# Two LayerNorm deviations on ScalarE with Ln and Exp, and head sums split by lag groups, in a three-layer decoder block

## The chip, the cores and the metric

The kernel runs on all 8 cores of one Trainium2 chip. Every core runs the same program on its own tokens, and no core sends anything to another. The metric is the time of one execution in device microseconds, taken from the slowest core. Below, TensorE is the matmul engine (PE in the rows, PEld its weight loads), VectorE is DVE, ScalarE is ACT, GpSimd is POOL, and SyncE (SP) issues the DMAs.

## The reference

There are 4 sequences of 256 tokens with 256 channels. Three residual layers follow one another, each behind a LayerNorm without weights:

```python
def _layernorm(x, axis=-1, eps=1e-05):
    m = jnp.mean(x, axis=axis, keepdims=True)
    v = jnp.var(x, axis=axis, keepdims=True)
    return (x - m) / jnp.sqrt(v + eps)

x = x + ssm(_layernorm(x), ...)                    # layer 1: state-space layer along the sequence
x = x + experts(_layernorm(x), token_ids, ctx)     # layer 2: y = (silu(h Wg[e]) * (h Wu[e])) Wd[e], e by token id
x = x + ffn(_layernorm(x), ...)                    # layer 3: linear attention over the 4 sequences
```

In the third layer the attention runs over the axis of length 4 (the batch), for each of the 256 positions and 16 heads: a causal sum with 8 dimensions per head, a routing by the sign of a projection, and a normalisation of each head's output:

```python
    qk = jnp.einsum('bhld,bhmd->bhlm', q_exp, k_exp) * HDK ** (-0.5)
    qk = qk * jnp.tril(jnp.ones((l, l), dtype=qk.dtype))       # l = 4
    o = jnp.einsum('bhlm,bhmd->bhld', qk, v)
    o = (o - mean(o)) / jnp.sqrt(var(o) + EPS)
    out = (jax.nn.silu(g) * o.reshape(b, l, d)) @ Wout
```

A query at place l sees the keys at l, l-1, ... down to 0. The distance is called the lag below: there are 4 pairs of lag 0, 3 of lag 1, 2 of lag 2 and 1 of lag 3, together 10.

## The kernel before

Each core owns 32 positions of all 4 sequences, 128 tokens, one per partition. For the first layer it also works on the tokens ahead of its own. For the second and third layer it works on its 128 tokens alone. Everything is float32. The code is written out engine by engine: one function per engine holds its instructions in the order in which they run, and semaphores (`wait_ge`, `then_inc`) are all that ties the engines together. No scheduler moves anything. All loads are issued on SyncE at the start, and the only DMA near the end stores the output.

**First layer.** The deviations of its LayerNorm are made on ScalarE in `deviation(b)`: an Ln with the epsilon as bias, then an Exp with scale -0.5, on two columns (lines 613 and 615). ScalarE holds one set of function tables at a time. The set with Ln and Exp is loaded at the start (line 601), the set with Silu at line 677, and the Ln and Exp set once more at line 772, for the head normalisation of the third layer.

**Second and third LayerNorm.** `normalise` on VectorE takes statistics (`st2`, `st3`, line 1078), aggregates them to mean and variance (`mv2`, `mv3`, line 1080) and adds the epsilon (`ve2`, `ve3`, line 1082). GpSimd then raises that column to the power -0.5 (`rs2` at line 888, `rs3` at line 890), and VectorE makes `h2` or `h3` (line 1084). TensorE transposes the result (lines 536 and 559).

**Second layer.** TensorE multiplies by the four experts (line 545), ScalarE makes `sg` by Silu (line 748), VectorE products and masks, TensorE the way back (line 551) into bank 3 of PSUM, on which the third LayerNorm reads.

**Third layer.** ScalarE scales one half of the transposed tokens (`acc3`, line 751), VectorE the other (line 1104), and VectorE adds the previous sequence's tokens in two taps (line 1108). ScalarE makes `xc3` by Silu, half by half (line 755), and TensorE projects (`project3`, line 566): first `w_delta` for the routing, then queries and keys, values, gate. VectorE works out the routing, the rotated keys `k_same` with their routing factor and the query `q`, and then four products `prod`, one per lag (line 1149), 320 columns in all: 10 pairs of 32 positions. TensorE sums them by head with two matmuls of 320 columns, one for each half of the value channels (`heads_m`, line 586), into banks 2 and 1. VectorE multiplies each half by the values (`pv`, line 1156), adds the lags up (line 1161), and ScalarE, TensorE, GpSimd and VectorE finish with the head normalisation, the gate and the last projection.

`keep_warm(n)` (line 348) issues n matmuls of a constant tile into bank 6, whose result nobody reads, so that TensorE is busy where it would wait. Their counts stand in one line of constants (`WARM_NORM` ahead of the transposes of both LayerNorms, `WARM_ROUTE` ahead of the first projection, `WARM_VALUES` ahead of and behind the head sums). A float32 matmul shows as two records in the trace.

Of the kernel before, what the change touches and what calls it, by code (L numbers as in the profile page):

```python
# [5 lines left out]
ALU = mybir.AluOpType  # L6
ACT = mybir.ActivationFunctionType
# [9 lines left out]
P = 128  # L17
B, L, D = 4, 256, 256
SMALL = 42
OWN = L // NCORES  # L20
# [3 lines left out]
KD = D // P  # L24
# [11 lines left out]
EPS = 1e-5  # L36
# [15 lines left out]
UNIT_BANKS = (6, 7, 2)  # L52


WARM_START, WARM_GATE, WARM_NORM, WARM_MASK, WARM_ROUTE, WARM_VALUES, WARM_HEADS = (11, 2, 2, 2), (2, 1), 8, 2, 6, (2, 4), (1, 2)


PAIR_AT = [sum(B - d for d in range(lag)) for lag in range(B)]
NPAIR = sum(B - d for d in range(B))
# [41 lines left out]
def decoder_layer(nc, t, out):  # L101
    ctx = ExitStack()
    with ctx:
# [6 lines left out]
        def sems(names):  # L110
            return (sem(name) for name in names.split())

        PS = ctx.enter_context(nc.psum_tensor("PS", [P, 8, 512], F32))
# [10 lines left out]
        heads_m = sb("heads_m", KD + 1, P)  # L124
# [10 lines left out]
        mhalf, eps_col, one_col, before_own = sb("mhalf", C), sb("eps_col", 1), sb("one_col", 1), sb("before_own", P)  # L135
# [18 lines left out]
        yzT, x1 = sb("yzT", MZ, P), sb("x1", D)  # L154
# [3 lines left out]
        st2, mv2, rs2, h2 = sb("st2", 6), sb("mv2", 2), sb("rs2", 1), sb("h2", D)  # L158
        ve2, hm, sg, p, pm, x2 = sb("ve2", 1), sb("hm", E, KD, P), sb("sg", KD, P), sb("p", KD, P), sb("pm", E, KD, P), \
# [3 lines left out]
        st3, mv3, ve3, rs3, h3 = sb("st3", 6), sb("mv3", 2), sb("ve3", 1), sb("rs3", 1), sb("h3", D)  # L163
# [6 lines left out]
        q, k, k_same, prod = sb("q", P), sb("k", P), sb("k_same", NPAIR, OWN), sb("prod", NPAIR, OWN)  # L170
        v, g, pv, o_sq, dev, inv_dev = sb("v", KD, NPAIR * OWN), sb("g", KD, P), sb("pv", KD, NPAIR * OWN), sb("o_sq", KD, P), \
# [26 lines left out]
        yzT_ps, yzT_sb, w_out_ready, o1_ps, x1_ready = sems("yzT_ps yzT_sb w_out_ready o1_ps x1_ready")  # L198
        ge_ready, mask_ready, ln2, rs2_ready, h2_ready, h2T_ps, hm_ready, up_ps, sg_ready, p_ready, pm_ready, \
            y2_ps, x2_ready = sems("ge_ready mask_ready ln2 rs2_ready h2_ready h2T_ps hm_ready up_ps sg_ready p_ready "  # L200
                                   "pm_ready y2_ps x2_ready")
        prep3, w3_ready, ln3, rs3_ready, h3_ready, h3T_ps, now3, now3_dve, conv3, xc3_ready, pr_ps = sems(
            "prep3 w3_ready ln3 rs3_ready h3_ready h3T_ps now3 now3_dve conv3 xc3_ready pr_ps")
# [11 lines left out]
        TOK_BANKS = (4, 0)  # L215
        YZT_BANKS = (5, 0)
        X2_BANK, K_BANK, O3_BANK = 3, 2, 7
        WEIGHT_BANKS, VAR_BANKS = (2, 1), (4, 0)
        WARM_BANK = UNIT_BANKS[0]
        OWN_TILE = B * (OWN + HALO)  # L220

# [18 lines left out]
        def by_batch(ap):  # L240
            return ap.rearrange("p (b t) -> p b t", b=B)
# [11 lines left out]
        def pairs(ap, lag):  # L253
            return ap[:, PAIR_AT[lag]:PAIR_AT[lag] + B - lag, :]
# [45 lines left out]
        def _(pe):  # L300
# [41 lines left out]

            pe.wait_ge(before_own_set, 2)

            def keep_warm(n):

                for _ in range(n):
                    pe.matmul(PS[:, WARM_BANK, 0:P], before_own[:, :], before_own[:, :], start=True, stop=True)  # L348

            keep_warm(WARM_START[0])  # L350

# [136 lines left out]
            for kd in range(KD):  # L488
                mm = pe.matmul(PS[:, Z_BANK, :], hT_own[:, kd, :], w_z[:, kd, :], start=(kd == 0), stop=(kd == KD - 1))  # L489
            mm.then_inc(z_ps, 1)  # L490
            pe.wait_ge(xc_own_ready, 2)
            for m in range(MZ):
                mm = pe.transpose(PS[:, 4, m * P:(m + 1) * P], xc_own[:, m, :], ident[:, :])
# [26 lines left out]
            for i in range(2):  # L520
                keep_warm(WARM_GATE[i])
                pe.wait_ge(yz_ready, i + 1)
                for m in range(2 * i, 2 * i + 2):
                    mm = pe.transpose(PS[:, YZT_BANKS[i], m % 2 * P:(m % 2 + 1) * P], yz[:, m * P:(m + 1) * P], ident[:, :])
                mm.then_inc(yzT_ps, 1)
            pe.wait_ge(w_out_ready, MZ)
            for m in range(MZ):
                pe.wait_ge(yzT_sb, m // 2 + 1)
                mm = pe.matmul(PS[:, 3, 0:D], yzT[:, m, :], w_out[:, m, :], start=(m == 0), stop=(m == MZ - 1))  # L529
# [5 lines left out]
            for kd in range(KD):  # L535
                mm = pe.transpose(PS[:, 0, kd * P:(kd + 1) * P], h2[:, kd * P:(kd + 1) * P], ident[:, :])
# [11 lines left out]
            for m in range(KD):  # L548
                for e in range(E):
                    pe.wait_ge(pm_ready, m * (E // 2) + e // 2 + 1)  # L550
                    mm = pe.matmul(PS[:, X2_BANK, 0:D], pm[:, e, m, :], experts_w[:, e, m, :],  # L551
                                   start=False, stop=(m == KD - 1 and e == E - 1))
# [28 lines left out]


            pe.wait_ge(in_heads, 32)
            pe.wait_ge(prod_ready, 1)
            for vd in range(KD):
                pe.matmul(PS[:, WEIGHT_BANKS[vd], 0:NPAIR * OWN], heads_m[:, vd, :], prod[:, :, :].rearrange("p n t -> p (n t)"),
                          start=True, stop=True).then_inc(weights_ps, 1)
            keep_warm(WARM_VALUES[1])
            for kd in range(KD):
                pe.wait_ge(sq3_ready, kd + 1)  # L590
                pe.matmul(PS[:, VAR_BANKS[kd], 0:P], heads_m[:, KD, :], o_sq[:, kd, :], start=True, stop=True)\
                  .then_inc(var_ps, 1)
                keep_warm(WARM_HEADS[kd])
            for kd in range(KD):
                pe.wait_ge(og_ready, kd + 1)
                mm = pe.matmul(PS[:, O3_BANK, 0:D], og[:, kd, :], w_out3[:, kd, :], start=(kd == 0), stop=(kd == KD - 1))  # L596
# [3 lines left out]
        def _(act):  # L600
# [142 lines left out]
                   .then_inc(yzT_sb, 1)  # L743
            squares(1)

            for m in range(KD):
                act.wait_ge(up_ps, m + 1)
                act.activation(sg[:, m, :], PS[:, 1 + m, 0:P], ACT.Silu).then_inc(sg_ready, 1)  # L748

            act.wait_ge(h3T_ps, 1)  # L750
            act.activation(acc3[:, 0, :, :], by_batch(PS[:, 4, 0:P]), ACT.Identity, scale=conv3_w[:, 0, 1:2])\
# [34 lines left out]
        def _(pool):  # L786
# [97 lines left out]

            pool.wait_ge(ms_ready, 1)
            pool.tensor_tensor(rms[:, :], ms[:, 0:1], mhalf[:, 0:1], ALU.pow).then_inc(rms_ready, 1)
            pool.wait_ge(ln2, 3)
            pool.tensor_tensor(rs2[:, :], ve2[:, :], mhalf[:, 0:1], ALU.pow).then_inc(rs2_ready, 1)
            pool.wait_ge(ln3, 3)
            pool.tensor_tensor(rs3[:, :], ve3[:, :], mhalf[:, 0:1], ALU.pow).then_inc(rs3_ready, 1)  # L890

            pool.wait_ge(in_small, 16)
            pool.wait_ge(q_sb, 1)
# [10 lines left out]
        def _(dve):  # L904
# [168 lines left out]
            dve.scalar_tensor_tensor(x1[:, :], PS[:, 3, 0:D], rms[:, :], x_own[:, :], ALU.mult, ALU.add)\  # L1073
               .then_inc(x1_ready, 1)

            def normalise(x, x_in, stat, mean_var, var_eps, ln, rstd, rstd_done, h, done):
                dve.wait_ge(x_in, 1)
                dve.bn_stats(stat[:, :], x).then_inc(ln, 1)
                dve.wait_ge(ln, 1)
                dve.bn_aggr(mean_var[:, :], stat[:, :]).then_inc(ln, 1)  # L1080
                dve.wait_ge(ln, 2)
                dve.tensor_scalar(var_eps[:, :], mean_var[:, 1:2], EPS, None, ALU.add).then_inc(ln, 1)  # L1082
                dve.wait_ge(rstd_done, 1)
                dve.tensor_scalar(h[:, :], x, mean_var[:, 0:1], rstd[:, :], ALU.subtract, ALU.mult)\
                   .then_inc(done, 1)


            normalise(x1[:, :], x1_ready, st2, mv2, ve2, ln2, rs2, rs2_ready, h2, h2_ready)
            dve.wait_ge(mask_ready, 1)
            dve.wait_ge(h2T_ps, 1)  # L1090
            for e in range(E):
# [2 lines left out]
            for m in range(KD):  # L1094
# [3 lines left out]
                for i in range(2):  # L1098
                    es = slice(i * E // 2, (i + 1) * E // 2)
                    dve.tensor_tensor(pm[:, es, m, :], p[:, m, :].unsqueeze(1).broadcast_to([P, E // 2, P]),  # L1100
                                      mask[:, es, :], ALU.mult).then_inc(pm_ready, 1)
            normalise(PS[:, X2_BANK, 0:D], y2_ps, st3, mv3, ve3, ln3, rs3, rs3_ready, h3, h3_ready)
            dve.wait_ge(h3T_ps, 1)
            dve.tensor_scalar(acc3[:, 1, :, :], by_batch(PS[:, 5, 0:P]), conv3_w[:, 1, 1:2], None, ALU.mult)\
               .then_inc(now3_dve, 1)
# [38 lines left out]
            dve.wait_ge(route, 4 + B)  # L1144
            dve.tensor_tensor(q[:, :], q[:, :], score[:, :], ALU.mult).then_inc(rotated, 1)
            dve.wait_ge(rotated, 4)
            for lag in range(B):
                keys = pairs(k_same, lag) if lag else by_batch(k[:, :])
                ins = dve.tensor_tensor(pairs(prod, lag), by_batch(q[:, :])[:, lag:, :], keys, ALU.mult)
            ins.then_inc(prod_ready, 1)  # L1150


            dve.wait_ge(v_sb, B)
            for kd in range(KD):
                dve.wait_ge(weights_ps, kd + 1)
                dve.tensor_tensor(pv[:, kd, :], PS[:, WEIGHT_BANKS[kd], 0:NPAIR * OWN], v[:, kd, :], ALU.mult)\
                   .then_inc(summed, 1)
            for lag in range(1, B):
                at, n = PAIR_AT[lag] * OWN, (B - lag) * OWN
# [71 lines left out]
```

## Time and profile before

| | us |
|---|---|
| median of 3 runs | 84.07 |
| lowest and highest of them | 83.54, 84.54 |
| the profiled execution | 83.56 |
| its span, slowest core (core 2) | 81.8 |
| spans of the 8 cores | 81.1 to 81.8 |
| mean granted TensorE clock of the cores | 0.993 to 1.000 of full |

The time of an execution is longer than the span by what lies ahead of the first and behind the last instruction. The profile numbers everything in microseconds from the span's start. The second LayerNorm lies at 53 to 55, the second layer at 56 to 64, the third LayerNorm at 64 to 66, the third layer from there to the end at about 79.5, and the store of the output after that.

### The profile page before, as it was taken

The numbers are of one execution on the slowest core, as the hardware profiler recorded it, in microseconds if no ns is written. First come the engines' busy times: TensorE is split into PE (matmuls) and PEld (weight loads), VectorE is DVE, ScalarE is ACT, GpSimd is POOL, SyncE is SP. The second block draws the span as 40 slices with busy tenths as digits, with TensorE's granted clock in tenths as the row PEclk, the third lists the DMA queues.
The fourth block names the chain that finished last, engine by engine and source line by source line (L and its number), as shares of the span: only waits on it lengthen the run. The fifth ranks groups of instructions, "written<-read, shape, count | busy, mean of one in ns | idle before, by whom it ended". The sixth has DMA issues, their size and how long they took to land.

```text
span 81.8 us, 1427 instructions; the slowest of 8 cores (81.1 to 81.8 us)
## 1 busy us (share of the span) xinstructions
PE 73.5 (90%) x510; PEld 53.8 (66%) x510; DVE 57.1 (70%) x146; ACT 37.1 (45%) x91; POOL 36.0 (44%) x59
## 2 busy tenths in 40 slices
PE   3998989999999999999999999968999989986660
PEld 3996978395485545635645547956998979965520
DVE  1164978879999969999999995267261465958130
ACT  6024477396679996636094405300110035490710
POOL 2001012398298399999999598520000200500400
PEclk9999999999999999999999999999999999999999
DMA  1978999999981000000000000000000000000001
GB/s 28 257 159 207 308 353 323 327 322 329 333 306 51 0 4 0 0 0 0 0 0 0 0 4 0 8 0 0 0 0 0 0 0 8 0 0 0 0 0 64
DMA packets 3463, 6.93 MB, mean 85 GB/s; under 512 B 512, under 2 KB 1664, under 8 KB 3328
## 3 DMA queue, kind: packets, MB, share of 16 engines
q1 hardware_dynamic: 3456, 6.84, 27.1%
q8 instruction: 4, 0.07, 0.3%
q14 instruction: 3, 0.02, 0.1%
HBM read 6.71 MB, written 0.13 MB: 84 GB/s over the span
## 4 chain that ended last, share of the span: by engine, by line
PE 52%; DVE 31%; ACT 6%; issue 6%; POOL 1%; DVEq 0%; ACTq 0%
DVE xc L958 10%; PE PS L348 8%; PE PS L379 6%; PE PS L545 5%; PE PS L358 4%; PE PS L551 4%; DVE past_src L1010 4%; PE PS L367 4%; PE PS L310 3%; PE PS L479 3%; PE PS L320 2%; PE PS L529 2%; PE PS L489 2%; PE PS L596 2%; PE PS L391 2%
## 5 line engine op out<-in xcount | busy, mean ns | idle before, releaser
L958 DVE SCALAR_TENSOR_TENSOR xc<-PS,small,xc 128x446 f32<-128x446 f32 (+2 forms) x30 | 19.1, 674 | 1.2 <-ACT xc L606 0.8
L348 PE MATMUL PS<-before_own 128*128 128x128 f32 x102 | 16.2, 310 | 1.4 <-DVE before_own L906 1.3
L348 PEld LDWEIGHTS PS<-before_own 128*128 128x128 f32 x102 | 15.0, 222 | 2.2 <-DVE before_own L906 1.3
L379 PE MATMUL PS<-hT,w_x 128*128 128x448 f32 x32 | 13.4, 546 | 0.0
L379 PEld LDWEIGHTS PS<-hT,w_x 128*128 128x128 f32 x32 | 5.6, 190 | 4.0 <-issue 3.4
L660 ACT ACTIVATE xc<-xc 128x448 f32<-128x448 f32 x10 | 5.5, 576 | 5.9 <-DVE xc L958 5.9
L606 ACT ACTIVATE xc<-PS,small 128x448 f32<-128x448 f32 x10 | 6.3, 626 | 1.6 <-PE PS L379 1.2
L794 POOL COPY hT_own<-hT 128x64 f32<-128x64 f32 x4 | 0.9, 236 | 12.3 <-ACT hT L619 12.3
L857 POOL TENSOR_TENSOR src<-xsd,ex_slot 128x512 f32<-128x512 f32 x6 | 6.3, 1090 | 0.0
L468 PEld LDWEIGHTS PS<-ident_sb,xc 128*128 128x128 f32 (+1 forms) x32 | 3.5, 134 | 3.2 <-issue 2.7
L452 PE MATMUL PS<-src,cbm 128*128 128x512 f32 x12 | 5.5, 593 | 0.0
L1010 DVE TENSOR_TENSOR past_src<-PS,w_past 128x512 f32<-128x512 f32 x8 | 5.3, 682 | 0.0
L468 PE MATMUL PS<-ident_sb,xc 128*128 128x128 f32 (+1 forms) x32 | 4.9, 279 | 0.3 <-ACT xc L660 0.2
L890 POOL TENSOR_TENSOR rs<-ve,mhalf 128x1 f32<-128x1 f32 x1 | 0.5, 547 | 9.8 <-DVE ve L1082 9.8
L949 DVE SCALAR_TENSOR_TENSOR xc_own<-PS,small,xc_own 128x128 f32<-128x128 f32 x18 | 4.8, 335 | 0.0
L912 DVE BATCH_NORM_STATS2 st<-x_all 128x6 f32<-128x256 f32 x8 | 3.0, 414 | 2.6 <-DMA x_all<-in_packed 2.6
L748 ACT ACTIVATE sg<-PS 128x128 f32<-128x128 f32 x2 | 0.6, 277 | 8.3 <-PE PS L545 8.3
L358 PE MATMUL PS<-hT,w_x 128*128 128x224 f32 x16 | 3.7, 362 | 0.7 <-ACT hT L619 0.7
L545 PEld LDWEIGHTS PS<-hm,experts_w 128*128 128x128 f32 x32 | 3.6, 192 | 0.6 <-issue 0.6
L545 PE MATMUL PS<-hm,experts_w 128*128 128x128 f32 x32 | 3.8, 278 | 0.2 <-DVE hm L1092 0.2
L619 ACT ACTIVATE hT<-PS 128x512 f32<-128x512 f32 x4 | 2.3, 596 | 3.1 <-PE PS L310 3.1
L551 PE MATMUL PS<-experts_w,pm 128*128 128x256 f32 x16 | 3.6, 380 | 0.0
(176 smaller groups left out, 139.4 us busy)
## 6 DMA issues: line engine op xcount, KB each, us to landing
x_all<-in_packed SPq DMA_DIRECT2D x4, 256.0 KB, 4.8
experts_w<-in_packed SPq DMA_DIRECT2D x1, 1024.0 KB, 12.3
w_x<-in_packed SPq DMA_DIRECT2D x1, 512.0 KB, 7.2
w_z<-in_packed SPq DMA_DIRECT2D x1, 512.0 KB, 7.6
w_out_sb<-in_packed SPq DMA_DIRECT2D x1, 512.0 KB, 9.9
w_qk<-in_packed SPq DMA_DIRECT2D x1, 512.0 KB, 11.7
cb_m<-in_packed SPq DMA_DIRECT2D x1, 448.0 KB, 8.6
rows<-in_packed SPq DMA_DIRECT2D x1, 288.0 KB, 7.7
```

The costliest lines, as they stand in the source:

```text
L348: pe.matmul(PS[:, WARM_BANK, 0:P], before_own[:, :], before_own[:, :], start=True, stop=True)
L358: mm = pe.matmul(unit_psum(n)[:, b, :], w_x[:, M_AT[m], kd, :], hT[:, kd, b, 0:PAST], start=(kd == 0), stop=(kd == KD - 1))
L379: mm = pe.matmul(unit_psum(n), w_x[:, M_AT[m], kd, :], hT[:, kd, 2 * pair:2 * pair + 2, 0:PAST], start=(kd == 0), stop=(kd == KD - 1))
L452: mm = pe.matmul(PS[:, LEVEL_BANKS[lv], :], cbm[:, s, :], src[:, s, :] if s < NS else xsd[:, :], start=(s == mine[0]), stop=(s == mine[-1]))
L468: mm = pe.transpose(tok_psum(n, c)[:, i * P:(i + 1) * P], xc[:, m, 2 * pair + i, c * P:c * P + ROWS[c]], ident[:, :])
L545: mm = pe.matmul(PS[:, 1 + m, 0:P], experts_w[:, e, kd, m * P:(m + 1) * P], hm[:, e, kd, :], start=(e == 0 and kd == 0), stop=(e == E - 1 ...
L551: mm = pe.matmul(PS[:, X2_BANK, 0:D], pm[:, e, m, :], experts_w[:, e, m, :], start=False, stop=(m == KD - 1 and e == E - 1))
L606: act.activation(xc[:, m, 2 * pair:2 * pair + 2, :], unit_psum(n), ACT.Identity, scale=conv_w[:, m, HALO:TAPS]).then_inc(past_taps[0], 1)
L660: act.activation(mine, mine, ACT.Silu).then_inc(xc_ready, 1)
L857: pool.tensor_tensor(heads(src[:, s, :]), heads(xsd[:, :]), over_head(ex_slot[:, s, :]), ALU.mult)\
L958: dve.scalar_tensor_tensor(mine[:, :, tap:], unit_psum(n)[:, :, 0:PAST - tap], conv_w[:, m, HALO - tap:TAPS - tap], mine[:, :, tap:], ALU. ...
L1010: dve.tensor_tensor(past_src[:, pair, :, :, m * P:(m + 1) * P].rearrange("p c b (h d) -> p (c b) h d", d=PH), PS[:, TOK_BANKS[n % 2], :].r ...
```

## The change

**Deviations.** A function `layer_deviation` on ScalarE makes Ln and Exp of one column for the second and the third LayerNorm. VectorE's addition of the epsilon and GpSimd's two powers are gone. Since Silu stands between, four table loads are written ahead of and behind the two places.

**Head sums.** The products of lag 0 now signal by themselves, and the products of lags 1 to 3 as a second group. TensorE sums each group by head for both halves of the value channels: two matmuls of 128 columns into banks 1 and 2, then two of 192 columns into banks 5 and 6. VectorE multiplies by the values group by group, both halves in one instruction, in place of half by half.

**Keep-warm matmuls.** One less ahead of each of the two LayerNorms' transposes (8 to 7), one less ahead of the head sums (2 to 1); those behind the head sums go to bank 3, since bank 6 is in use.

```diff
-WARM_START, WARM_GATE, WARM_NORM, WARM_MASK, WARM_ROUTE, WARM_VALUES, WARM_HEADS = (11, 2, 2, 2), (2, 1), 8, 2, 6, (2, 4), (1, 2)
+WARM_START, WARM_GATE, WARM_NORM, WARM_MASK, WARM_ROUTE, WARM_VALUES, WARM_HEADS = (11, 2, 2, 2), (2, 1), 7, 2, 6, (1, 4), (1, 2)
-        WEIGHT_BANKS, VAR_BANKS = (2, 1), (4, 0)
+        WEIGHT_BANKS, VAR_BANKS = (1, 5), (4, 0)
...
-            pe.wait_ge(prod_ready, 1)
-            for vd in range(KD):
-                pe.matmul(PS[:, WEIGHT_BANKS[vd], 0:NPAIR * OWN], heads_m[:, vd, :], prod[:, :, :].rearrange("p n t -> p (n t)"),
-                          start=True, stop=True).then_inc(weights_ps, 1)
-            keep_warm(WARM_VALUES[1])
+            for part, pairs_of in enumerate((slice(0, B), slice(B, NPAIR))):
+                pe.wait_ge(prod_ready, part + 1)
+                for vd in range(KD):
+                    mm = pe.matmul(PS[:, WEIGHT_BANKS[part] + vd, pairs_of.start * OWN:pairs_of.stop * OWN], heads_m[:, vd, :],
+                                   prod[:, pairs_of, :].rearrange("p n t -> p (n t)"), start=True, stop=True)
+                mm.then_inc(weights_ps, 1)
+            keep_warm(WARM_VALUES[1], X2_BANK)
...
+            def layer_deviation(ln, mean_var, log, rstd, rstd_done):
+                act.wait_ge(ln, 2)
+                act.activation(log[:, :], mean_var[:, 1:2], ACT.Ln, bias=eps_col[:, :]).then_inc(ln, 1)
+                act.wait_ge(ln, 3)
+                act.activation(rstd[:, :], log[:, :], ACT.Exp, scale=-0.5).then_inc(rstd_done, 1)
+
+            act.preload_act_table_set("natural_log_exp_and_others")
+            layer_deviation(ln2, mv2, ve2, rs2, rs2_ready)
+            act.preload_act_table_set("silu_and_others")
             for m in range(KD):
                 act.wait_ge(up_ps, m + 1)
                 act.activation(sg[:, m, :], PS[:, 1 + m, 0:P], ACT.Silu).then_inc(sg_ready, 1)
+            act.preload_act_table_set("natural_log_exp_and_others")
+            layer_deviation(ln3, mv3, ve3, rs3, rs3_ready)
+            act.preload_act_table_set("silu_and_others")
...
-            pool.wait_ge(ln2, 3)
-            pool.tensor_tensor(rs2[:, :], ve2[:, :], mhalf[:, 0:1], ALU.pow).then_inc(rs2_ready, 1)
-            pool.wait_ge(ln3, 3)
-            pool.tensor_tensor(rs3[:, :], ve3[:, :], mhalf[:, 0:1], ALU.pow).then_inc(rs3_ready, 1)
...
-                dve.tensor_scalar(var_eps[:, :], mean_var[:, 1:2], EPS, None, ALU.add).then_inc(ln, 1)
...
-            for lag in range(B):
-                keys = pairs(k_same, lag) if lag else by_batch(k[:, :])
-                ins = dve.tensor_tensor(pairs(prod, lag), by_batch(q[:, :])[:, lag:, :], keys, ALU.mult)
+            dve.tensor_tensor(pairs(prod, 0), by_batch(q[:, :]), by_batch(k[:, :]), ALU.mult).then_inc(prod_ready, 1)
+            for lag in range(1, B):
+                ins = dve.tensor_tensor(pairs(prod, lag), by_batch(q[:, :])[:, lag:, :], pairs(k_same, lag), ALU.mult)
             ins.then_inc(prod_ready, 1)
...
-            for kd in range(KD):
-                dve.wait_ge(weights_ps, kd + 1)
-                dve.tensor_tensor(pv[:, kd, :], PS[:, WEIGHT_BANKS[kd], 0:NPAIR * OWN], v[:, kd, :], ALU.mult)\
+            for part, cols in enumerate((slice(0, P), slice(P, NPAIR * OWN))):
+                dve.wait_ge(weights_ps, part + 1)
+                dve.tensor_tensor(pv[:, :, cols], PS[:, WEIGHT_BANKS[part]:WEIGHT_BANKS[part] + KD, cols], v[:, :, cols], ALU.mult)\
                    .then_inc(summed, 1)
```

What stands in a row on ScalarE from the end of the first layer (`yzT`, `yz_sq`) to the start of the third (`acc3`, `xc3`), before:

```order
L741 ACTIVATE yzT<-PS 128x256 x2
L735 ACTIVATE yz_sq,ms<-yz 128x256
L748 ACTIVATE sg<-PS 128x128 x2
L751 ACTIVATE acc3<-PS,small 128x128
L755 ACTIVATE xc3<-acc3 128x128 x2
```

and after, up to `acc3`:

```order
L743 ACTIVATE yzT<-PS 128x256 x2
L737 ACTIVATE yz_sq,ms<-yz 128x256
L755 ACT_TABLE_LOAD
L751 ACTIVATE ve2<-mv2,eps_col 128x1
L753 ACTIVATE rs2<-ve2 128x1
L757 ACT_TABLE_LOAD
L760 ACTIVATE sg<-PS 128x128 x2
L761 ACT_TABLE_LOAD
L751 ACTIVATE ve3<-mv3,eps_col 128x1
L753 ACTIVATE rs3<-ve3 128x1
L763 ACT_TABLE_LOAD
L766 ACTIVATE acc3<-PS,small 128x128
```

Each Ln and Exp pair (of `mv2` into `rs2`, of `mv3` into `rs3`) stands between a load of its own set and a load of the Silu set, and the fourth load stands directly ahead of `acc3`.

On TensorE from the projection of the gate to the first head normalisation, before:

```order
L566 MATMUL PS<-xc3,w_v 128x128 x4
L566 MATMUL PS<-xc3,w_g 128x128 x4
L348 MATMUL PS<-before_own 128x128 x2
L586 MATMUL PS<-prod,heads_m 128x320 x2
L348 MATMUL PS<-before_own 128x128 x4
L591 MATMUL PS<-o_sq,heads_m 128x128
```

and after:

```order
L566 MATMUL PS<-xc3,w_v 128x128 x4
L566 MATMUL PS<-xc3,w_g 128x128 x4
L348 MATMUL PS<-before_own 128x128
L587 MATMUL PS<-prod,heads_m 128x128 x2
L587 MATMUL PS<-prod,heads_m 128x192 x2
L348 MATMUL PS<-before_own 128x128 x4
L593 MATMUL PS<-o_sq,heads_m 128x128
```

One keep-warm matmul is left ahead of the head sums, and the two of 320 columns have become two of 128 and two of 192. On VectorE four products and the values stand in the same order as before, with other shapes (`pv` twice 128x320 before, 128x2x128 and 128x2x192 after).

## Rows read from the trace of the kernel before

**Rows 1.** The page: busy time by engine, and granted TensorE clock in 40 slices.

```profile
PE 73.5 (90%) x510; PEld 53.8 (66%) x510; DVE 57.1 (70%) x146; ACT 37.1 (45%) x91; POOL 36.0 (44%) x59
...
PEclk9999999999999999999999999999999999999999
```

**Rows 2.** The chain at the second LayerNorm: start us, us, what.

```profile
53.84 0.19 DVE mv L1080
...
54.29 0.56 POOL rs L888
...
54.88 0.42 DVE h L1084
```

**Rows 3.** The chain at the third LayerNorm.

```profile
64.23 0.19 DVE mv L1080
...
65.27 0.55 DVE h L1084
...
66.31 1.34 PE PS L348 x12
```

**Rows 4.** The chain at the head sums.

```profile
71.95 0.71 DVE prod L1149 x4
...
72.79 0.79 PE PS L586 x2
...
73.67 0.97 DVE pv L1156 x2
```

**Rows 5.** Timeline, first layer: start us, us, engine, line, operation, idle before.

```profile
4.63 0.18 DVE L915 BATCH_NORM_AGGREGATE mv<-st 128x2 f32<-128x6 f32 x1
4.91 0.29 ACT L613 ACTIVATE ve<-mv,eps_col 128x2 f32<-128x2 f32 x1 [2.91 <-DVE mv L915]
...
5.24 0.20 ACT L615 ACTIVATE rs<-ve 128x2 f32<-128x2 f32 x1
...
5.47 0.41 DVE L921 TENSOR_SCALAR x_all<-x_all,mv,rs 128x256 f32<-128x256 f32 x1 [0.66 <-ACT rs L615]
```

**Rows 6.** Timeline from the third LayerNorm's transposes to the first projection.

```profile
66.34 0.37 ACT L751 ACTIVATE acc<-PS,small 128x128 f32<-128x128 f32 x1 [5.76 <-PE PS L559]
66.34 0.35 DVE L1104 TENSOR_SCALAR acc<-PS,small 128x128 f32<-128x128 f32 x1 [0.53 <-PE PS L559]
66.73 0.54 DVE L1108 SCALAR_TENSOR_TENSOR acc<-PS,small,acc 128x96 f32<-128x96 f32 x2
67.08 0.54 ACT L755 ACTIVATE xc<-acc 128x128 f32<-128x128 f32 x2 [0.37 <-DVE acc L1108]
...
67.53 0.68 PE L566 MATMUL PS<-xc,w_delta 128*128 128x128 f32 x4
```

**Rows 7.** Timeline of ScalarE around one table load, and before the second LayerNorm.

```profile
24.38 1.28 ACT L677 ACT_TABLE_LOAD   x1
25.68 0.94 ACT L681 ACTIVATE xc_own<-xc_own 128x384 f32<-128x384 f32 x2
...
51.56 0.19 ACT L735 ACTIVATION_READ_ACCUMULATOR yz_sq<-yz 128x1 f32 x1
```

**Rows 8.** Single lines: count, duration ns min/median/max, first and last start us.

```profile
L748 ACT ACTIVATE sg<-PS x2: 277/277/277, 58.5 to 60.3; 128x128 f32<-128x128 f32 x2
...
L566 PE MATMUL PS<-xc,w_delta x4: 275/276/349, 67.5 to 67.9; 128*128 128x128 f32 x4
...
L586 PE MATMUL PS<-prod,heads_m x4: 433/433/507, 72.8 to 73.7; 128*128 128x320 f32 x4
...
L1001 DVE TENSOR_TENSOR terms<-PS,level_scale x2: 681/682/682, 45.1 to 46.3; 128x512 f32<-128x512 f32 x2
```

**Rows 9.** Timeline of TensorE and VectorE at the head sums.

```profile
71.88 0.71 PE L348 MATMUL PS<-before_own 128*128 128x128 f32 x4
71.95 0.29 DVE L1149 TENSOR_TENSOR prod<-q,k 128x128 f32<-128x128 f32 x1
...
72.79 1.32 PE L586 MATMUL PS<-prod,heads_m 128*128 128x320 f32 x4 [0.20 <-DVE prod L1149]
```

More of the change, by code:

```diff
@@ L343, in _, with keep_warm @@
             pe.wait_ge(before_own_set, 2)
-            def keep_warm(n):
+            def keep_warm(n, bank=WARM_BANK):
                 for _ in range(n):
-                    pe.matmul(PS[:, WARM_BANK, 0:P], before_own[:, :], before_own[:, :], start=True, stop=True)
+                    pe.matmul(PS[:, bank, 0:P], before_own[:, :], before_own[:, :], start=True, stop=True)
             keep_warm(WARM_START[0])
@@ L592, in _ @@
                   .then_inc(var_ps, 1)
-                keep_warm(WARM_HEADS[kd])
+                keep_warm(WARM_HEADS[kd], X2_BANK)
             for kd in range(KD):
@@ L1074, in _, with normalise @@
                .then_inc(x1_ready, 1)
-            def normalise(x, x_in, stat, mean_var, var_eps, ln, rstd, rstd_done, h, done):
+            def normalise(x, x_in, stat, mean_var, ln, rstd, rstd_done, h, done):
                 dve.wait_ge(x_in, 1)
@@ L1085, in normalise @@
                    .then_inc(done, 1)
-            normalise(x1[:, :], x1_ready, st2, mv2, ve2, ln2, rs2, rs2_ready, h2, h2_ready)
+            normalise(x1[:, :], x1_ready, st2, mv2, ln2, rs2, rs2_ready, h2, h2_ready)
             dve.wait_ge(mask_ready, 1)
@@ L1101, in _ @@
                                       mask[:, es, :], ALU.mult).then_inc(pm_ready, 1)
-            normalise(PS[:, X2_BANK, 0:D], y2_ps, st3, mv3, ve3, ln3, rs3, rs3_ready, h3, h3_ready)
+            normalise(PS[:, X2_BANK, 0:D], y2_ps, st3, mv3, ln3, rs3, rs3_ready, h3, h3_ready)
             dve.wait_ge(h3T_ps, 1)
```

## The prediction

> **What bounds the kernel now.** I read the page first: TensorE is busy 90% of the span, at nine tenths or more of the full granted clock in all 40 slices [rows 1]. That share says little about this change, because many of those matmuls only keep TensorE busy between stages. I therefore followed the chain of waits through the three places that the diff touches. What to see there: the chain runs through one short instruction after another on different engines, with nothing else in the way, so a shorter step there ends the run earlier by its own length.
>
> At the second LayerNorm the aggregate starts at 53.84 and ends at 54.03; VectorE's `h` starts only at 54.88 [rows 2]. At the third the same stretch is 64.23 + 0.19 = 64.42 to 65.27 [rows 3]. Each is 0.85 us, the larger part GpSimd's power of one column (0.56). At the head sums the chain waits for all four products (71.95 to 72.66), then for the first pair of matmul records (72.79 to 73.58), then for both value products (73.67 to 74.64) [rows 4].
>
> **The deviations.** Removed from each chain: the addition on VectorE, the power on GpSimd and their two hand-overs. Added: Ln and Exp on ScalarE. The first layer of this kernel already does just that, on two columns: aggregate 4.63 to 4.81, Ln 4.91 to 5.20, Exp 5.24 to 5.44, VectorE's next step 5.47 [rows 5]. From the end of the aggregate to VectorE's start that is 5.47 - 4.81 = 0.66. So each LayerNorm goes from 0.85 to 0.66, and I take 0.20 saved at each, 0.40 together. Bounds: one column instead of two could make Ln no longer than Exp (0.20), so 0.57 and 0.28 saved; if both took the 0.37 of ScalarE's 128-column step with an operand per partition [rows 6], the stretch would be 0.10 + 0.37 + 0.04 + 0.37 + 0.03 = 0.91, and 0.06 lost. The two-column row is the same instruction in the same order, hence 0.66. No DMA and no queue is passed by this move; GpSimd's next step after the two powers waits for `q_act` of the third layer anyway, so it gains nothing there.
>
> **The four table loads.** One takes 1.28: the load at 24.38 ends at 25.66, and the next activation starts at 25.68 [rows 7]. Each of the four sits in front of a step on ScalarE's queue, so each needs cover:
> - The first stands behind the sum of squares, which ends at 51.56 + 0.19 = 51.75 [rows 7]. It ends near 53.05, and Ln is due at 54.03 + 0.10 = 54.13: cover 1.1.
> - The second follows the first Exp (about 54.66) and ends near 55.95; the first `sg` is due at 58.5 less 0.2 [rows 8]: cover over 2.
> - The third follows the second `sg` (60.3 + 0.28 = 60.6) and ends near 61.9; Ln is due at 64.5: cover over 2.
> - The fourth has none to spare. The second Exp ends near 64.42 + 0.10 + 0.29 + 0.04 + 0.20 = 65.05, the load at 66.35. ScalarE's `acc3` starts at 66.34 now [rows 6] and would be wanted 0.20 sooner, at 66.14. It is late by 0.22 and ends near 66.36 + 0.37 = 66.73. Who waits: VectorE's second tap, which is also held by VectorE's own two steps (66.34 to 66.69, then the first of two taps that last from 66.73 to 67.27, so about 67.0 now and 66.8 after). So the tap slips by 0.05 at most. Behind it stands the second `xc3`, done at 67.62 now. TensorE's first projection starts at 67.53 behind twelve keep-warm records, and it reads that half only with its third record, at about 67.8. That leaves 0.1. I cost the fourth load at nothing, with the keep-warm run as the cover; without the cover it costs 0.05, and if the tap does not overlap as I read it, 0.22.
>
> **A rule against this.** The row shows 0.02 between the end of a load and the activation behind it [rows 7]. The Trainium skill (ScalarE: Activation LUTs, section What ACT_TABLE_LOAD costs) states about 1283 ns for the load and about 1380 ns of drain beside it, 2.66 us for every switch. By that figure the fourth load would be some 1.4 us later than by the row and would be a loss; the length of the load agrees with the trace, the drain is not seen behind the load at 24.38, and so the sum goes by the row.
>
> **The split head sums.** Removed: the wait for the products of lags 1 to 3 before TensorE starts. The first product ends at 71.95 + 0.29 = 72.24 [rows 9], not 72.66. With the same 0.14 to TensorE (72.65 to 72.79 now), the first part starts at 72.38; the one keep-warm matmul that is left starts at 71.88 as the two do now, and half of their 0.71 is over by then [rows 9]. Four records of 128 columns last 0.68 in the first projection [rows 6], one of them 0.275 [rows 8], so they are (0.68 - 0.275) / 3 = 0.135 apart. Four of 320 columns last 1.32 [rows 9] and one of them 0.433 [rows 8], so 0.30 apart. By columns, 192 are 0.19 apart and 0.33 long. First part: 72.38 to 73.06. Second part: first record near 72.92 (its products are there since 72.66 + 0.14 = 72.80), the fourth at 72.92 + 3 x 0.19 = 73.49, end 73.82. Now it ends at 72.79 + 1.32 = 74.11.
>
> VectorE's first product (256 elements) starts near 73.15 and is done before 73.7, since two products of 320 take 0.97 [rows 4]. The second has 384 elements: between 0.49 for 320 and 0.68 for 512 [rows 8], about 0.55. It starts 0.09 behind TensorE, at 73.91, and ends at 74.46; now the pair ends at 74.64. That is 0.18, and somewhat more if the start-up contained in both spacings is paid once; I take 0.20. What is late next is the second product, since VectorE now waits for TensorE where it ran back to back. Bounds: the whole lead of 0.42 between first and last product on one side. On the other, if the first part could start no earlier than now, it ends at 72.79 + 1.44 = 74.23, VectorE at 74.87, 0.23 lost. The moved banks put nothing new on the path: each bank was read long before.
>
> **Fewer keep-warm matmuls.** One of eight goes at each LayerNorm. It is two records, some 0.135 apart by the above, so the run ends 0.27 sooner, and `h` comes 0.20 sooner: TensorE idles 0.07 longer ahead of the transposes. I cost it at nothing, since no slice shows a lowered clock around the gaps that are there now [rows 1].
>
> **Sum.** 0.20 + 0.20 + 0.20 = 0.60. The profiled execution took 83.56, its span 81.8 and 1.8 around it; 83.56 - 0.60 = 82.96. The three runs have a median of 84.07, which is 0.51 above the profiled one, so I expect 83.47, rounded 83.5. This is 0.7% less. About 1% is what a measurement of this kernel can tell from no change, so most of the chance lies there.
>
> **Rivals.**
> 1. *More is saved.* Ln on one column is as short as Exp (0.28 at each), and TensorE follows the products with nearly the whole lead (0.35): 0.9, so 82.65, on the runs 83.15. For it: one column is less than two, and start-up is counted generously. Against it: Exp and Ln differ by 0.09 in each row, and the second value product is longer than either of the old ones.
> 2. *The split or the fourth load gives its part back.* The second value product waits so long that the split is worth nothing, or ScalarE's `acc3` pushes the third layer back by the 0.2 that its LayerNorm saved: 0.4 is left at either, 0.2 at both, so 83.2 to 83.4, on the runs 83.7 to 83.9. For it: both margins are about 0.1. Against it: the keep-warm run in front of the projections.
> 3. *Slower: a switch holds ScalarE longer than its load's row.* The loads in the trace with idle time behind them cannot exclude it; only the one at 24.38 speaks against. Priced at two loads (2.57): the first ends at 54.34, 0.2 late, and eats the second LayerNorm's gain. The fourth ends at 67.62, `acc3` at 68.0, the tap at 68.4, `xc3` at 68.76 against 67.62 now, so TensorE is 1.0 later. Sum 1.0 - 0.2 for the split = 0.8 lost: 84.4, on the runs 84.9. It decides from a hold of about 1.4, where the margin of 0.1 is used up; at about 2.0 nothing of the 0.6 is left. The 2.66 us of the Trainium skill (ScalarE: Activation LUTs, section What ACT_TABLE_LOAD costs) would be a hold of this kind.
>
> **Chances and range.** Forecast (0.45 to 0.85 saved) 0.54; rival 1 0.17; rival 2 0.22; rival 3 0.07. The bounds of the terms reach from 0.98 saved to 0.35 lost, but the ends are not likely together. From the forecast to rivals 1 and 2 the times on the runs go from 83.1 to 83.9; the median of a few runs that scatter from 83.54 to 84.54 adds about 0.35 on each side. Range 82.7 to 84.3. Faster by over 1% (0.84 or more): rival 1 and the part of the forecast that scatter lifts over the line, 0.28. Slower by over 1%: 0.06. Within: 0.66.
>
> **What would show it.** In the profile after: aggregate end to `h` start near 0.66 in both LayerNorms, with Ln near 0.29 and Exp near 0.20; no GpSimd power behind `rms`. Four more loads of 1.28 on ScalarE, the fourth ending about 0.2 after TensorE's transposes, `acc3` 0.02 behind it, and the first projection still behind keep-warm records. The first head-sum record about 0.14 behind the first product, and the last value product ending some 2.5 after the first product starts (2.69 now). I am wrong if an activation stands idle behind a load, if the chain goes through ScalarE before the projections, if value products start no earlier against the products, or if the granted clock falls in any slice after 52.

## The result and the profile after

| | before | after |
|---|---|---|
| median of 20 runs, us | 84.09 | 83.53 |
| lowest and highest, us | 83.54, 85.38 | 83.08, 84.15 |
| ratio, 95% interval | | 0.9925 (0.9903 to 0.9946) |
| profiled execution, us | 83.56 | 83.56 |
| span of core 2 in it, us | 81.8 | 80.9 |

The kernel is 0.56 us faster at the median, inside the range and close to the 0.60 of the sum. Some executions, of the kernel before too, are slow (up to 91.7 us), and all ratios, and the medians and spans of the experiments below, leave those out. The two profiled executions took the same time, which is chance of two kinds. The one of before lies at the low end of its runs. In the one of after the slowest core is another one: on cores 6 and 7 the granted clock was 0.81 of full for some 6 us of the first layer, ahead of everything that was changed. Three windows of core 6, ahead of the stretch, in it and at its end (us; busy time and count of PE, PEld, DVE, ACT and POOL; PEclk, DMA share, GB/s):

```profile
19.00:20.00 1.00, 1.00 (x4) 0.38 (x2) 0.96 (x4) 0.75 (x3) 0.84 (x3) 1.00 0.96 303
...
23.00:24.00 1.00, 1.00 (x75) 1.00 (x65) 1.00 (x6) 0.68 (x2) 1.00 (x2) 0.81 0.76 277
26.00:27.00 1.00, 1.00 (x6) 0.66 (x5) 1.00 (x2) 1.00 (x3) 0.98 (x2) 0.94 0.03 12
```

In all 20 executions of after, cores 6 and 7 have a mean clock of only 0.980 to 0.991, and one of them ends last (once level with core 5). The slowest of the eight spans is 81.72 in the mean, the slowest of the other six cores 81.08. So the times of after hold a loss of some 0.6 (an estimate, 81.72 - 81.08). Whether the kernel before lost as much in its 20 executions is not known: only the profiled one has clocks on record, and cores 6 and 7 are at full clock there in these windows. Where no core of either kernel was held back like this, in the two repeats below, the medians fell by 0.81 and 0.54. That 0.56 came so near to 0.60 is therefore in part luck.

So I read core 2, which is also the core of the rows of before, and whose granted clock was full. The chain of waits of core 2 at the two LayerNorms (start us, us, what):

```profile
53.79 0.19 DVE mv L1091
...
54.01 0.30 ACT ve L751
...
54.33 0.21 ACT rs L753
...
54.57 0.02 DVEq L1093
...
54.64 0.42 DVE h L1094
...
64.00 0.19 DVE mv L1091
...
64.85 0.55 DVE h L1094
...
65.44 0.44 PE PS L559 x2
65.89 1.34 PE PS L348 x12
```

Against [rows 2, 3]: from the end of the aggregate to `h` 54.64 - 53.98 = 0.66 and 64.85 - 64.19 = 0.66, where it was 0.85; the twelve keep-warm records behind the transposes still take 1.34 and still end last ahead of the projection. ScalarE's timeline on core 2 has the four loads:

```profile
51.72 1.28 ACT L755 ACT_TABLE_LOAD   x1
...
54.55 1.28 ACT L757 ACT_TABLE_LOAD   x1
...
60.37 1.28 ACT L761 ACT_TABLE_LOAD   x1
...
64.76 1.28 ACT L763 ACT_TABLE_LOAD   x1
66.05 0.37 ACT L766 ACTIVATE acc<-PS,small 128x128 f32<-128x128 f32 x1
66.66 0.53 ACT L770 ACTIVATE xc<-acc 128x128 f32<-128x128 f32 x2 [0.24 <-DVE acc L1118]
```

The fourth ends at 66.04 and `acc3` starts at 66.05, with no idle time in between. That is 0.17 behind the end of TensorE's transposes (65.44 + 0.44 = 65.88), and it was 66.34 - 66.31 = 0.03 [rows 3, 6]. The head sums on core 2, timeline (a count of x8 is four matmuls, two records each):

```profile
71.46 0.49 PE L348 MATMUL PS<-before_own 128*128 128x128 f32 x2
71.52 0.29 DVE L1157 TENSOR_TENSOR prod<-q,k 128x128 f32<-128x128 f32 x1
...
71.96 1.33 PE L587 MATMUL PS<-prod,heads_m 128*128 128x128 f32 x8
72.75 0.42 DVE L1166 TENSOR_TENSOR pv<-PS,v 128x256 f32<-128x256 f32 x1 [0.53 <-PE PS L587]
...
73.33 0.56 DVE L1166 TENSOR_TENSOR pv<-PS,v 128x384 f32<-128x384 f32 x1 [0.16 <-PE PS L587]
```

Against [rows 4, 9]: TensorE starts 0.15 behind the end of the first product and needs 1.33 for eight records, where four needed 1.32. The last value product ends at 73.89, which is 2.37 after the first product starts; it was 2.69. From the aggregate of the second LayerNorm to the end of the values it is 73.90 - 53.79 = 20.11, and it was 74.64 - 53.84 = 20.80: 0.69 saved on the chain.

### The profile page after: what moved, and what is told of

It reads as the page before. It is cut to its first block, busy times and chain, and to the rows that moved or that the text cites. A ratio compares the mean times of both kernels' runs of the same rounds, so it can differ in the third digit from the quotient of the medians.

```text
span 81.8 us, 1429 instructions; the slowest of 8 cores (80.3 to 81.8 us)
## 1 busy us (share of the span) xinstructions
PE 72.9 (89%) x508; PEld 53.2 (65%) x508; DVE 57.4 (70%) x144; ACT 43.5 (53%) x99; POOL 34.9 (43%) x57
## 4 chain that ended last, share of the span: by engine, by line
PE 51%; DVE 27%; ACT 9%; issue 5%; DMA 4%; DVEq 0%; ACTq 0%
DVE xc L969 10%; PE PS L379 7%; PE PS L545 5%; PE PS L358 4%; PE PS L551 4%; PE PS L566 4%; DVE past_src L1021 4%; PE PS L367 4%; DMA x_all<-in_packed 4%; PE PS L348 3%; PE PS L479 3%; PE PS L310 2%; PE PS L320 2%; PE PS L529 2%; PE PS L489 2%
## 5 line engine op out<-in xcount | busy, mean ns | idle before, releaser
L348 PE MATMUL PS<-before_own 128*128 128x128 f32 x96 | 14.8, 303 | 1.4 <-DVE before_own L917 1.3
L348 PEld LDWEIGHTS PS<-before_own 128*128 128x128 f32 x96 | 13.7, 216 | 2.1 <-DVE before_own L917 1.3
L379 PE MATMUL PS<-hT,w_x 128*128 128x448 f32 x32 | 14.1, 570 | 0.0
L379 PEld LDWEIGHTS PS<-hT,w_x 128*128 128x128 f32 x32 | 5.8, 197 | 4.2 <-issue 3.7
L905 POOL TENSOR_TENSOR q_parts<-q_act,small 128x256 f32<-128x256 f32 x1 | 0.6, 618 | 16.7 <-ACT q_act L776 16.7
L367 PEld LDWEIGHTS PS<-hT,w_x 128*128 128x128 f32 x24 | 2.9, 190 | 0.8 <-issue 0.8
```

The source lines that it names most:

```text
L348: pe.matmul(PS[:, bank, 0:P], before_own[:, :], before_own[:, :], start=True, stop=True)
L367: mm = pe.matmul(own_psum(m), w_x[:, M_AT[m], kd, :], hT[:, kd, :, PAST - HALO:], start=(kd == 0), stop=(kd == KD - 1))
L379: mm = pe.matmul(unit_psum(n), w_x[:, M_AT[m], kd, :], hT[:, kd, 2 * pair:2 * pair + 2, 0:PAST], start=(kd == 0), stop=(kd == KD - 1))
```

## The experiments

Each with five rounds against the kernel before; kernels sent together ran on the same chip and share the runs of the kernel before. "Stretch" is that from the aggregate of the second LayerNorm to the end of the value products on core 2 in the profiled execution. "Span" is the mean over the eight cores and all runs that are compared; it scatters less than the time, which the slowest core alone sets.

| kernel | stretch | span | median us | ratio, interval |
|---|---|---|---|---|
| before | 20.80 | 81.67 to 81.69 | 83.78 to 83.88 | 1 |
| LayerNorms alone | 20.44 | 81.27 | 83.34 | 0.9941 (0.992 to 0.9962) |
| split alone | 20.49 | 81.45 | 83.91 | 1.0002 (0.9969 to 1.0036) |
| changed, again | 20.12 | 81.00 | 83.07 | 0.9917 (0.9891 to 0.9944) |
| changed, third | 20.11 | 81.06 | 83.24 | 0.9936 (0.9919 to 0.9954) |
| three groups | 20.13 | 81.15 | 83.42 | 0.9944 (0.9923 to 0.9965) |
| fourth load twice | 21.26 | 82.19 | 84.48 | 1.0087 (1.0065 to 1.011) |
| no cover | 20.13 | 81.55 | 84.24 | 1.0055 (1.0017 to 1.0092) |
| GpSimd, no epsilon | 20.25 | 81.17 | 83.31 | 0.9955 (0.9932 to 0.9978) |
| keep-warm as before | 20.11 | 80.97 | 83.08 | 0.9924 (0.9903 to 0.9946) |
| one wait | 19.97 | 80.86 | 82.96 | 0.9905 (0.9888 to 0.9922) |
| late wait first | 19.77 | 80.63 | 82.76 | 0.9875 (0.9856 to 0.9894) |

My theory was that the two parts are short steps on one chain and add, with the fourth load just covered. The rivals: one part makes the whole gain, or the fourth load gives part of it back.

**The LayerNorms alone.** The changed kernel with the head sums, products, values and their keep-warm counts of before.

> The kernel before with the LayerNorm part of the change alone: Ln and Exp with the four table loads, 7 keep-warm matmuls, head sums as before. If the terms add (theory): from the end of the aggregate to h 0.66 at both LayerNorms against 0.85, the first projection still behind its twelve keep-warm records, 0.38 us less in all, ratio 0.995 to 0.996. If the fourth load gives the third LayerNorm's part back (rival): 0.2 us less, ratio 0.998, and the first projection starts more than 1.4 after the transposes. If the split makes the whole gain: ratio 1.000.

The stretch is 0.36 shorter (0.38 was expected), the span 0.40, the ratio 0.9941. The deviations bring to the time what they save on the chain, and the fourth load takes no measurable part of it back.

**The split alone.** The changed kernel with `normalise` and GpSimd's powers of before, 8 keep-warm matmuls ahead of both transposes.

> The kernel before with the split of products, head sums and values alone, deviations on GpSimd as before. If the terms add (theory): from the start of the first product to the end of the values 2.38 against 2.69, 0.31 us less in all, ratio 0.996 to 0.997. If the split is worth nothing by itself (rival): 2.6 to 2.7, ratio 1.000.

The timeline of its core 2 has the shorter stretch:

```profile
72.00 0.29 DVE L1149 TENSOR_TENSOR prod<-q,k 128x128 f32<-128x128 f32 x1
...
73.81 0.56 DVE L1158 TENSOR_TENSOR pv<-PS,v 128x384 f32<-128x384 f32 x1 [0.16 <-PE PS L587]
```

73.81 + 0.56 - 72.00 = 2.37 as in the changed kernel, and the stretch of the table is 0.31 shorter. Yet the time did not fall: 1.0002, with an interval that ends at 0.9969 below. The span fell by 0.22. The shorter chain is shown; that it shortens the time by itself is not, as the scatter of the slowest core is as large. The two parts together give 0.67 less span, and 0.40 + 0.22 = 0.62.

**The changed kernel again,** twice, beside other experiments.

> The changed kernel once more, on the same chip as the three others. Theory: ratio 0.9925 within its interval of 0.9903 to 0.9946, the sum of the two parts alone. If the parts share a cause or hinder each other: less than their sum by 0.1 us or more.

> The changed kernel on the same chip as the two others. Theory: ratio 0.991 to 0.993 as twice before.

0.9917 and 0.9936, either inside the first interval. In none of these twelve executions has a core a mean clock below 0.992, so the stretch at 0.81 does not come with the kernel. What sets it off stays open.

**Three groups.** Lag 0, lag 1, and lags 2 and 3, each with its own pair of banks. The main part of the edit:

```diff
-        WEIGHT_BANKS, VAR_BANKS = (1, 5), (4, 0)
+        WEIGHT_BANKS, VAR_BANKS = (1, 5, 3), (4, 0)
+        PAIR_GROUPS = (slice(0, PAIR_AT[1]), slice(PAIR_AT[1], PAIR_AT[2]), slice(PAIR_AT[2], NPAIR))
```

> The changed kernel with three lag groups (lag 0, lag 1, lags 2 and 3) in place of two, each with its own pair of banks; the keep-warm matmuls behind go to bank 7. If VectorE's last product is what ends last in the two groups (theory): it shrinks from 384 to 192 elements, 0.56 to 0.36 us, TensorE ends some 0.05 later with 12 records for 8, so 0.1 to 0.2 us less than the changed kernel, ratio to before 0.990 to 0.992. If TensorE's records set the end (rival): the four extra records cost 0.1 or more and nothing is gained, ratio to before 0.993 or more.

The rival holds. Core 2, chain of waits, then the line of the head sums (count, ns min/median/max, first and last start, forms):

```profile
72.35 1.56 PE PS L588 x12
...
73.93 0.37 DVE pv L1170
```

```profile
L588 PE MATMUL PS<-prod,heads_m x12: 248/275/348, 72.3 to 73.6; 128*128 128x96 f32 x8, 128*128 128x128 f32 x4
```

Twelve records take 1.56 where eight took 1.35. In the trace the starts of records of 96 columns are mostly 0.11 apart, as those of 128 columns are, so four records more for the same columns cost 0.21. VectorE's last product is 0.20 shorter (0.37 for 0.57). Smaller groups buy VectorE's 0.2 with TensorE's 0.2.

**The fourth load twice.**

```diff
             layer_deviation(ln3, mv3, ve3, rs3, rs3_ready)
+            act.preload_act_table_set("natural_log_exp_and_others")
             act.preload_act_table_set("silu_and_others")
```

> The changed kernel with one more table load (the Ln and Exp set again) between the second deviation and the load of the Silu set, so that ScalarE is held by 2.57 instead of 1.28. If the keep-warm run covers the fourth load with a margin of 0.1 to 0.2 and no more (theory): acc3 starts 1.28 later against the transposes, the first projection 1.0 to 1.15 later, and the time is 1.0 to 1.15 more than the changed kernel's, ratio to before 1.003 to 1.007. If the fourth load has far more cover than that (rival): under 0.5 more. If it has none: the whole 1.28.

Core 2, chain of waits:

```profile
64.64 1.28 ACT L763
...
65.93 1.28 ACT L764
...
67.22 0.37 ACT acc L767
67.59 0.20 ACT xc L771
...
67.93 0.78 PE PS L566 x3
```

Now the chain goes through ScalarE: load, load, `acc3`, projection. The stretch is 1.15 longer than the changed kernel's, at the upper end of what was expected, the span 1.2. Of the 1.28 added only 0.13 was hidden. The ratio, 1.0087, lies above the expected 1.003 to 1.007. In three of the six executions two to four cores have a mean clock of 0.975 to 0.981, in the profiled one none. Over the cores at 0.992 or more the mean span is 82.11, 1.1 above the changed kernel's. So a part of the ratio goes with the clock; where it fell in those executions is not on record. This is also a part of rival 3: a hold of 2.57 behind the second Exp makes the kernel slower than before, by 0.73 us at the ratio of 1.0087. A longer hold at the other three loads was not tried.

The second load starts 1.29 after the first, and the next activation 0.01 after its end. The Trainium skill (ScalarE: Activation LUTs, section What ACT_TABLE_LOAD costs) gives a switch 2.66 us. The length of the load agrees with the skill, a drain beside it is not seen, and the measurement decides.

**No cover.** `WARM_ROUTE` 0 for 6 in the changed kernel.

> The changed kernel without the six keep-warm matmuls between the third LayerNorm's transposes and the first projection. If these cover the fourth load (theory): the projection's first record starts about 0.1 sooner, when the first half of xc3 is there, and its third record waits for the second half, so the routing step behind it starts no more than 0.1 sooner: ratio to before within 0.002 of the changed kernel's. If the keep-warm run itself holds the projections back (rival): 0.3 or more is gained. If the granted clock falls for want of work in the gap: the 28 records of the projections, 3.27 now, become longer.

On core 2 the stretch is the changed kernel's (20.13). On cores 1, 4 and 6 the granted clock fell, and the time rose: 1.0055. TensorE on core 6, windows and timeline, and then the same line of the changed kernel on core 2:

```profile
67.00:67.50 0.50, 0.50 (x5) 0.50 (x6) 0.00 (x0) 0.00 (x0) 0.00 (x0) 1.00 0.00 0
67.50:68.00 0.50, 0.50 (x5) 0.50 (x4) 0.36 (x2) 0.07 (x1) 0.00 (x0) 0.51 0.00 0
70.00:71.00 1.00, 1.00 (x7) 1.00 (x6) 0.03 (x1) 0.00 (x0) 0.86 (x2) 0.54 0.00 0
71.00:72.00 1.00, 1.00 (x11) 1.00 (x11) 0.96 (x4) 0.09 (x1) 0.00 (x0) 1.00 0.00 0
```

```profile
65.22 0.44 PE L559 MATMUL PS<-ident_sb,h 128*128 128x128 f32 x2 [0.39 <-DVE h L1094]
66.89 0.68 PE L566 MATMUL PS<-xc,w_delta 128*128 128x128 f32 x4 [1.23 <-ACT xc L770]
67.41 3.52 PE L566 MATMUL PS<-xc,w_qk 128*128 128x128 f32 x16
```

```profile
67.63 1.95 PE L566 MATMUL PS<-xc,w_qk 128*128 128x128 f32 x16
```

After 1.23 us of idle time the clock stayed full until about 67.5, then was at half (1.2 GHz) until about 70.9, and the 16 records of queries and keys took 3.52 where the changed kernel needs 1.95. All eight cores have this gap of 1.23, and five of them kept the clock, so the gap alone does not decide. But the fall comes with the kernel: in each of its nine executions two to five cores have a mean clock of 0.972 to 0.979. The mean span of those cores is 82.06. That of the cores at 0.992 or more is 80.95, as in the changed kernel (80.97 with the keep-warm counts of before, on the same chip). So those keep-warm matmuls cover the fourth load at no measurable cost in time, and without them the clock falls on some cores, which accounts for the loss.

**Deviations on GpSimd without the addition.** GpSimd takes the power of the variance itself, and the kernel leaves the epsilon out of both LayerNorms. Here the second:

```diff
+            pool.wait_ge(ln2, 2)
+            pool.tensor_tensor(rs2[:, :], mv2[:, 1:2], mhalf[:, 0:1], ALU.pow).then_inc(rs2_ready, 1)
```

> The changed kernel with the deviations on GpSimd again: its power taken of the variance itself, with neither VectorE's addition nor a table load; the epsilon is left out of the second and third LayerNorm. If the gain at the LayerNorms is the step and hand-over removed, and not ScalarE as such (theory): 0.07 + 0.56 + 0.03 = 0.66 from the aggregate to h, as with Ln and Exp, and the time of the changed kernel within 0.1 us. If Ln and Exp are the gain (rival): nearer 0.85 from the aggregate to h, and 0.4 us more than the changed kernel.

Neither 0.66 nor 0.85, and the span is 0.2 longer than that of the kernel with the keep-warm counts of before on the same chip, where a time within 0.1 was expected. Core 2, chain of waits at the third LayerNorm:

```profile
64.72 0.19 DVE mv L1082
...
64.98 0.56 POOL rs L892
...
65.57 0.02 DVEq L1084
...
65.64 0.55 DVE h L1085
```

65.64 - 64.91 = 0.73. More than half of the gain, 0.12 of 0.19, comes without Ln and Exp, with the addition gone. The other 0.07 is theirs: from the aggregate's end to the end of the power it is 0.63, to the end of Exp in the changed kernel 0.56. The 0.10 between the power and `h` was 0.03 before; the row DVEq, a step of VectorE's queue on the line of the wait, stands in it, as it stands between Exp and `h` in the changed kernel.

**Keep-warm counts as before.** `WARM_NORM` 8 for 7, `WARM_VALUES` (2, 4) for (1, 4) in the changed kernel.

> The changed kernel with the keep-warm counts of before (8 ahead of both LayerNorms' transposes, 2 ahead of the head sums). If fewer keep-warm matmuls gain nothing by themselves (theory): the run ends before h at both LayerNorms, and the second matmul ahead of the head sums holds them back by 0.1 at most; the time of the changed kernel within 0.1 us. If the cut is needed for the split to gain (rival): the first head-sum record starts 0.2 or more later against the first product, and 0.2 us of the split's 0.31 is lost.

20.11 and 0.9924: the cut of the counts gains and costs nothing that can be measured. With two keep-warm matmuls the head sums start 0.19 behind the first product, with one 0.15, and in either kernel they end 1.77 after that product starts.

**One wait.** In the changed kernel `h` waits twice, first for VectorE's own aggregate, then for Exp, which itself came after the aggregate. (Before, the addition took the first of these waits.)

```diff
-                dve.wait_ge(ln, 2)
                 dve.wait_ge(rstd_done, 1)
```

> The changed kernel without VectorE's wait for its own aggregate ahead of h at both LayerNorms; the wait for Exp behind it, which comes later, stays. If the second wait costs VectorE's sequencer a step of its own after Exp has signalled (theory: Exp to h takes 0.10, where the first layer and GpSimd's power before took 0.03): Exp to h falls to 0.03, 0.07 at each, 0.14 us less than the changed kernel. If 0.10 is what ScalarE to VectorE takes here (rival): no change.

Core 2, chain of waits at the second LayerNorm:

```profile
54.45 0.21 ACT rs L753
54.66 0.03 issue
54.68 0.42 DVE h L1093
```

The step of the queue is gone and `h` starts 0.02 to 0.03 behind Exp. The stretch is 0.14 shorter, the span 0.2. The theory holds.

**The late wait first.** The same with the order of waits changed at five more places, and a wait long met left out at a sixth. For instance:

```diff
-            dve.wait_ge(mask_ready, 1)
             dve.wait_ge(h2T_ps, 1)
+            dve.wait_ge(mask_ready, 1)
```

> The same, and at five more places on the chain the waits of one instruction are written in another order, the one that ends last first, or a wait long met is left out (the sum and the gate of the first layer, hm, the first expert matmul, the first head sum, the squares of the third layer). If only the wait written first costs nothing (theory): 0.06 to 0.09 us less at each of six to seven places on the chain, 0.4 to 0.5 us less than the changed kernel, ratio to before 0.986 to 0.988. If the number of waits counts and not their order (rival): no more than the 0.2 of the waits that are gone, ratio 0.990 or more.

Core 2, chain of waits at `hm`, and the same place in the changed kernel:

```profile
55.68 0.45 PE PS L536 x2
...
56.16 0.43 DVE hm L1102
...
56.64 0.38 PE PS L546
```

```profile
55.11 0.45 PE PS L536 x2
...
55.59 0.02 DVEq L1100
...
55.65 0.44 DVE hm L1102
...
56.23 0.80 PE PS L545 x5
```

Transposes to `hm`: 0.02 for 0.09; `hm` to TensorE: 0.04 for 0.14. The ratio to before is 0.9875, that is 0.5 us faster than the changed kernel on the same chip (82.76 against 83.24): faster than both. Both places have as many waits as they had, so it is the order that counts there: the wait that ends last costs least when it is written first. In the changed kernel the DVEq rows stand on the lines of the second waits (1093, 1100). The Trainium skill (Perfetto Trace Analysis, section Identifying Dependency Chains) says that additional wait conditions of an instruction that waits for several engines may be put into instructions ahead of it. The DVEq rows agree with that.

## Why the prediction held

- **Deviations.** 0.66 was forecast at either place and 0.66 measured. Its pieces were not as I put them: from the aggregate to Ln it takes 0.03, not 0.10, and from Exp to `h` 0.10, not 0.03. That the two misses cancel is luck. The second is the doubled wait that is left where the addition was, which I read over; without it (one wait: 64.82 - 64.23 = 0.59) a LayerNorm saves 0.26, not 0.19. The 0.10 came from the first layer's row, and there a second wait (`pool_const`, line 622) is written ahead of that for the aggregate. That this made its 0.07 is likely, but no run shows it.
- **Table loads.** 1.28 each with nothing idle behind the fourth, three of them far from the chain, the fourth late by 0.14 where I had 0.22. The hidden part is as forecast: the margin was put at 0.1, and a second load showed 0.13 left.
- **Split.** This term was mis-sized: 0.20 forecast, 0.31 to 0.32 measured. The step that failed is TensorE's run: I spaced the records of both parts by runs that each held a start-up, and so had 1.44 for what takes 1.33. In the trace the second record starts 0.18 after the first, and then those of 128 columns are 0.11 apart (I had 0.135), those of 192 columns 0.16 (0.19). A further 0.05 is the hand-over to the second value product: I took 0.09 from the first product of before, where the chain has a row DVEq at 73.61, and 0.02 to 0.04 was measured. TensorE's start (0.15 behind the first product), the late second product and its 0.56 came as described.
- **Keep-warm matmuls.** Nothing, as forecast.
- **Sum.** 0.60 forecast, 0.69 on the chain, 0.56 between the medians of 20 runs, which the clock of cores 6 and 7 blurs. In the time alone only the LayerNorm part is shown by itself; the split is shown on the chain and in the mean span.
- **Rivals.** More saved (0.9): no. The split or the fourth load giving back its part: no. The slower case did not come about, but its price at the fourth load was near: 1.0 later than before was forecast for a doubled hold, which is 1.2 later than a kernel whose third LayerNorm saves 0.2, and 1.15 was measured.

## What to carry to other kernels

On a chain of short steps, cost a step with its two hand-overs, and look in the chain for rows of a queue: they show a second wait, which cost 0.07 to 0.10 here, where the steps beside it took 0.20 to 0.55, and was mended by dropping it or by writing the latest wait first. A table load can stand in front of the chain for nothing if other work covers it; measure the margin by doubling the load. Before keep-warm work is taken out of a gap because nothing waits for it, look at the granted clock of every core in more than one execution.

## What the runs showed that I had not expected

- A second wait that ends last cost VectorE 0.07 and TensorE, ahead of the first expert matmul, 0.10 (0.14 against 0.04).
- After 1.23 us without TensorE work the granted clock fell to half on three cores of eight, and only 0.6 to 1.2 us after work was back. Cores with such a fall ended 1.1 us later (82.06 against 80.95).
- A granted clock of 0.81 on two cores for 6 us of the first layer. Their mean clock was low in all 20 executions of the first comparison and in none of the later ones of this kernel.
